# The phase stage of a two-layer network on one core: a batch's tail placed inside the next batch's work, and the normalisation after the stage moved into it

**Profiler page.** How to read it: one execution, slowest core, us unless ns; L and a number is a source line. 1 busy time by engine, 2 the same in 40 slices (tenths; PEclk the granted TensorE clock), 3 DMA queues, 4 the chain that set the end, 5 groups by cost and what they waited for, 6 DMA issues and landing times. The chain is left out here.

```text
span 5387.6 us, 72176 instructions
## 1 busy us (share of the span) xinstructions
PE 4725.5 (88%) x28132; PEld 3108.0 (58%) x28132; DVE 3304.6 (61%) x3937; ACT 2124.8 (39%) x3450; POOL 1122.3 (21%) x848
## 2 busy tenths in 40 slices
PE   5879999999999755599997778774999999979999
PEld 3512222222222144488886334434899999968888
DVE  5578888888888344322222687775677676644443
ACT  1037777776677501122222434332222222223332
POOL 1432112222211020244442000000233333310000
PEclk9979999999999875799998889886999999989999
DMA  6543454443444184443433101109645444455543
GB/s 215 184 68 56 62 86 78 66 78 67 76 70 70 46 309 147 130 81 81 86 79 91 59 24 47 47 26 316 136 100 99 99 99 98 97 157 181 175 177 129
DMA packets 470402, 578.35 MB, mean 107 GB/s; under 512 B 32032, under 2 KB 384672, under 8 KB 461728
## 3 DMA queue, kind: packets, MB, share of 16 engines
q1 hardware_dynamic: 262816, 399.15, 28.6%
q10 hardware_dynamic: 182784, 142.62, 11.2%
q0 software_dynamic: 24576, 33.57, 3.8%
HBM read 297.23 MB, written 227.67 MB: 97 GB/s over the span
## 5 line engine op out<-in xcount | busy, mean ns | idle before, releaser
L743 DVE TENSOR_REDUCE att_nmx<-att_s 128x1 f32<-128x1024 f32 x1024 | 1204.9, 1219 | 230.9 <-PE att_s L653 227.6
L729 ACT ACTIVATE att_pt<-att_sT 128x512 f32<-128x512 f32 x2048 | 1058.9, 603 | 470.2 <-PE att_sT L670 469.6
L653 PE MATMUL att_s<-att_KT,att_QT 96*128 96x512 bf16 x2048 | 790.1, 390 | 48.1 <-DMA att_KT<-att_hi 38.0
L670 PE MATMUL att_sT<-att_QT,att_KT 128*128 128x512 bf16 x2048 | 778.2, 383 | 6.1 <-ACT att_pt L729 6.1
L1895 POOL TENSOR_TENSOR sl_lg<-sl_lg,sl_sm 128x512 f32<-128x512 f32 x256 | 319.5, 1269 | 1498.6 <-DVE sl_sm L2033 1498.6
L670 PEld LDWEIGHTS att_sT<-att_QT,att_KT 128*128 128x128 bf16 x2048 | 197.6, 97 | 650.1 <-ACT att_pt L729 466.9
L684 PE MATMUL att_o<-att_pt,att_va 128*32 128x512 f32 x4096 | 553.4, 607 | 0.0
L1906 PE MATMUL sl_lp<-sl_phi,sl_xT 128*128 (+1 forms) x4160 | 491.0, 277 | 36.5 <-DMA sl_xT<-xnT 22.8
L1906 PEld LDWEIGHTS sl_lp<-sl_phi,sl_xT 128*128 128x128 f32 x4160 | 478.4, 193 | 43.5 <-issue 43.5
L2146 PE MATMUL cb_op<-cb_y,cb_exT 128*128 128x256 f32 x2048 | 485.5, 380 | 0.0
L1944 PE MATMUL sl_acc<-sl_lg,sl_xn 128*128 128x128 f32 x4096 | 478.3, 275 | 0.0
(11 more groups left out here) (217 smaller groups left out, 6075.3 us busy)
## 6 DMA issues: line engine op xcount, KB each, us to landing
lg<-sl_raw ACTq DMA_DIRECT2D x128, 512.0 KB, 6.0
cb_ex<-lg SPq DMA_DIRECT2D x64, 1024.0 KB, 5.9
xnT<-n_xnT ACTq DMA_DIRECT2D x48, 512.0 KB, 5.5
n_x<-x SPq DMA_DIRECT2D x18, 1024.0 KB, 10.2
sl_w<-in_L_ffn_W SPq DMA_DIRECT2D x68, 256.0 KB, 3.5
qk<-qkv_turned ACTq DMA_DIRECT2D x64, 256.0 KB, 3.2
att_qin<-qk SPq DMA_DIRECT2D x64, 256.0 KB, 9.1
xn<-n_xn ACTq DMA_DIRECT2D x16, 1024.0 KB, 9.6
```

Source lines behind the costliest of these rows:

```text
L653: ins = pe.matmul(s[i % 2][:, c, :], QT[n % NB][0:ROWS, h, t * P:(t + 1) * P], KT[n % NB][0:ROWS, h, c * 512:(c + 1) * 512], start=True, s ...
L670: pe.matmul(sT[:, idx % 3, :], KT[g % NB][:, h, kt * P:(kt + 1) * P], QT[g % NB][:, h, step // 4 * 512:(step // 4 + 1) * 512], start=True, ...
L729: act.activation(pt[:, step % 2, h, c, :], sT[:, idx % 3, :], ACT.Exp, scale=HD ** -0.5).then_inc(exp_done, 1)
L743: dve.tensor_reduce(nmx[n % 2][:, t, h:h + 1], s[i % 2][:].rearrange("p c k -> p (c k)"), AX.X, ALU.max, negate=True).then_inc(freed, 1)
```

**Timings so far.**

| what | us |
|---|---|
| measured time, median of 3 (lowest to highest) | 5393.15 (5390.27 to 5396.76) |
| span of the profiled execution | 5387.6 |
| PE, DVE, ACT, POOL busy in the span | 4725.5, 3304.6, 2124.8, 1122.3 |
| the chain that ended last, over its recorded part: PE | 10% of the span |

**Task.**

```python
x = x + _L0_attn_ref(_layernorm(x), ...)     # attention
x = x + _L0_ffn_ref(_layernorm(x), ...)      # routed experts
x = x + _L1_attn_ref(_layernorm(x), ...)     # the phase stage
x = x + _L1_ffn_ref(_layernorm(x), ...)      # soft slots, soft combine

def _L1_attn_ref(x, pos_phases, ...):
    pos_cos, pos_sin = cos(pos_phases[:L]), sin(pos_phases[:L])
    pos_values = x @ Wpv + bpv
    pos_ret = (pos_cos * cumsum(pos_cos * pos_values) + pos_sin * cumsum(pos_sin * pos_values)) / sqrtD
    key_ph = tanh(x @ Wk + bk) * pi
    key_cos, key_sin = cos(key_ph), sin(key_ph)
    kv_values = x @ Wkv + bkv
    gh = gelu(concatenate([x, shift1(x)]) @ Wg1 + bg1)
    gates = sigmoid(gh @ Wg2 + bg2)
    kv_mem_cos = cumsum(shift1(key_cos) * kv_values * gates)
    kv_mem_sin = cumsum(shift1(key_sin) * kv_values * gates)
    gate_cumsum = maximum(cumsum(gates), 1.0)
    kv_ret = (key_cos * kv_mem_cos + key_sin * kv_mem_sin) / (sqrt(gate_cumsum) * sqrtD)
    bw = softmax(gelu(x @ Wb1 + bb1) @ Wb2 + bb2)
    blended = bw[..., 0:1] * pos_ret + bw[..., 1:2] * kv_ret
    return x + layernorm(blended, ln_g, ln_b) @ Wo + bo
```

**Patch.**

`phases` is written out for all eight batches instead of looping. In pass `p` the tail of batch `p - 1` (mean, centring, outputs, variance) is issued between pieces of batch `p`: on VectorE the centring comes after the first half's rotation, the scaling of the outputs after the first half's running sums. The running sums write over their own input. The PSUM slots (X, Y, Z, W) are given to products by a fixed list. The third `normalise` is gone from the program: its statistics, scaling (now on ScalarE), transposes and stores are done per batch on the output rows while they are still on the chip, and `soft_slots` reads the new arrays `xn3` and `xnT3`. Small bias vectors come as one packed array, the loads of the stage are put in another order, and the residual rows have two buffers. Some calls that choose the ScalarE function table ahead are added. The diff, cut to its core, with added lines save at the end:

```diff
--- before.py
+++ after.py
+def phases(nc, xnT_d, x_d, ppT_d, cols_d, wpv, wk, wkv, wg1, wb1, wo, ident_d, out_d, xn3_d, xnT3_d):
...
+    SPREAD = {"wo": "Z", "mean": "Z", "outA": "W", "outB": "X", "var": "Y", "k1": "Z", "gh0": "Y", "kv1": "Z", "pv1": "W",
+              "gh1": "X", "bh": "Y", "trA": "W", "trB": "Y", "gate": "Z", "z": "X", "k0": "W", "kv0": "X", "pv0": "Y"}
+    FIRST = {"pv0": "W", "k0": "Y"}
+    def products_of(p):
+        if p < 0:
+            return [("pv0", 0), ("gh0", 0), ("wo", 0), ("gh1", 0), ("bh", 0), ("gate", 0), ("z", 0), ("k0", 0), ("kv0", 0)]
+        last, here, ahead = p >= 1, p < B, p + 1 < B
+        return ([(n, p - 1) for n in ("mean", "outA", "outB", "var") if last] + [("k1", p)] * here
+                + [("gh0", p + 1)] * ahead + [(n, p) for n in ("kv1", "pv1") if here]
+                + [(n, p + 1) for n in ("gh1", "bh") if ahead] + [(n, p - 1) for n in ("trA", "trB") if last]
+                + [(n, p + 1) for n in ("gate", "z", "k0", "kv0", "pv0") if ahead])
+    bank, turn_of, taken_so_far = {}, {}, {"X": 0, "Y": 0, "Z": 0, "W": 0}
+    for p in range(-1, B + 1):
+        for product in products_of(p):
+            s = FIRST.get(product[0], SPREAD[product[0]]) if p < 0 else SPREAD[product[0]]
+            bank[product], turn_of[product] = s, taken_so_far[s]
+            taken_so_far[s] += 1
...
+                def channels_in(p):
+                    if p >= 2:
+                        arrived(sp, ("pv1", p - 2))
+                    for k in range(KD):
+                        sp.dma_start(xT[p % 2][:, k, 1:], xnT_d[k, :, p * T:(p + 1) * T]).then_inc(x_in[p % 2], 16)
...
+                channels_in(0)
+                sp.dma_start(wpv_s[:], by_k(wpv)).then_inc(main_in, 16)
+                sp.dma_start(wg1_s[:], by_k(wg1)).then_inc(front_in, 16)
+                sp.dma_start(col[:], cols_d).then_inc(col_in, 16)
+                sp.dma_start(cosP[:], by_k(ppT_d)).then_inc(pp_in, 16)
+                sp.dma_start(wb1_s[:], by_k(wb1)).then_inc(front_in, 16)
+                sp.dma_start(wo_s[:], by_k(wo)).then_inc(wo_in, 16)
+                sp.dma_start(wk_s[:], by_k(wk)).then_inc(main_in, 16)
+                sp.dma_start(wkv_s[:], by_k(wkv)).then_inc(main_in, 16)
+                channels_in(1)
+                residual_in(0)
+                sp.dma_start(ident[:], ident_d).then_inc(ident_in, 16)
+                for p in range(B + 1):
+                    if p >= 1:
+                        gone(sp, ("outA", p - 1))
+                        gone(sp, ("outB", p - 1))
+                        sp.dma_start(rows(out_d, p - 1), base[(p - 1) % 2][:]).then_inc(x3_stored, 16)
+                    if 1 <= p < B:
+                        residual_in(p)
+                    if p >= 1:
+                        sp.wait_ge(xn_ready, FLOOR + p)
+                        sp.dma_start(rows(xn3_d, p - 1), xn[:]).then_inc(xn_stored, 16)
+                    if p + 2 < B:
+                        channels_in(p + 2)
+                    if p >= 1:
+                        gone(sp, ("trA", p - 1))
+                        gone(sp, ("trB", p - 1))
...
+                def outputs(name, p):
...
+                def turn(name, p):
+                    room((name, p))
+                    if name == "trA":
+                        pe.wait_ge(xn_ready, FLOOR + p + 1)
+                    q = ps[bank[name, p]]
+                    for k in range(KD):
+                        for t in range(4):
+                            tt = (name == "trB") * 4 + t
+                            ins = pe.transpose(q[:, k, t * P:(t + 1) * P], xn[:, tt, k * P:(k + 1) * P], ident[:])
+                    ins.then_inc(made[bank[name, p]], 1)
...
+                for p in range(B + 1):
+                    if p >= 1:
+                        mean(p - 1)
+                        outputs("outA", p - 1)
+                        outputs("outB", p - 1)
+                        variance(p - 1)
+                    if p < B:
+                        projected("k1", p)
+                    if p + 1 < B:
+                        pe.wait_ge(x_in[(p + 1) % 2], FLOOR + 32 * ((p + 1) // 2 + 1))
+                        hidden(0, p + 1)
+                    if p < B:
+                        projected("kv1", p)
+                        projected("pv1", p)
+                    if p + 1 < B:
+                        hidden(1, p + 1)
+                        branch(p + 1)
+                    if p >= 1:
+                        turn("trA", p - 1)
+                        turn("trB", p - 1)
+                    if p + 1 < B:
+                        gate(p + 1)
+                        blend(p + 1)
+                        projected("k0", p + 1)
+                        projected("kv0", p + 1)
+                        projected("pv0", p + 1)
...
+                def keys(mo, p):
+                    u = 2 * p + mo
+                    name = f"k{mo}"
+                    arrived(act, (name, p))
+                    if p >= 1:
+                        act.wait_ge(kv_turned, FLOOR + u - 1)
+                    act.activation(ks[mo][:, 1:], flat[bank[name, p]], ACT.Tanh, bias=column(BK + mo)
+                                   ).then_inc(freed[bank[name, p]], 1)
+                    gone(act, (name, p))
+                    act.activation(kc[mo][:, 1:], ks[mo][:, 1:], ACT.Abs).then_inc(absed, 1)
+                    act.wait_ge(absed, FLOOR + u + 1)
+                    act.activation(ks[mo][:, 1:], ks[mo][:, 1:], ACT.Sin, scale=PI_IN)
+                    act.activation(kc[mo][:, 1:], kc[mo][:, 1:], ACT.Sin, scale=-PI_IN, bias=half_pi[:, 0:1]
+                                   ).then_inc(k_ready, 1)
...
+                def norm_deviation(p):
+                    act.wait_ge(var_ready, FLOOR + p + 1)
+                    act.activation(nrstd[:], mv[:, :, 1], ACT.Sqrt, bias=eps[:, 0:1]).then_inc(ndev_ready, 1)
+                def normal(p):
+                    act.wait_ge(nmr_ready, FLOOR + p + 1)
+                    if p >= 1:
+                        act.wait_ge(xn_stored, FLOOR + 16 * p)
+                        gone(act, ("trB", p - 1))
+                    for t in range(NT):
+                        ins = act.activation(xn[:, t, :], base[p % 2][:, t, :], ACT.Identity, bias=nmr[:, t:t + 1],
+                                             scale=nrstd[:, t:t + 1])
+                    ins.then_inc(xn_ready, 1)
+                def take_turned(p):
+                    if p >= 1:
+                        act.wait_ge(xnT_stored, FLOOR + 32 * p)
+                    for half, name in enumerate(("trA", "trB")):
+                        arrived(act, (name, p))
+                        act.activation(xnT[:, :, half * 512:(half + 1) * 512], ps[bank[name, p]][:], ACT.Copy
...
+                for p in range(B + 1):
+                    if p >= 1:
+                        squares(p - 1)
+                        deviation(p - 1)
+                    if p < B:
+                        act.preload_act_table_set("silu_and_others")
+                        keys(1, p)
+                    if p + 1 < B:
+                        front("gh0", p + 1)
+                    if p >= 1:
+                        norm_deviation(p - 1)
+                        normal(p - 1)
+                    if p + 1 < B:
+                        front("gh1", p + 1)
+                        front("bh", p + 1)
+                    if p >= 1:
+                        take_turned(p - 1)
+                    if p + 1 < B:
+                        gates(p + 1)
+                        shares(p + 1)
+                        act.preload_act_table_set("natural_log_exp_and_others")
+                        roots(p + 1)
+                        act.preload_act_table_set("silu_and_others")
+                        keys(0, p + 1)
...
+                def scan_positions(mo, p):
+                    gone(dve, (f"pv{mo}", p))
+                    dve.tensor_tensor_scan(pa[:], ones[:], pa[:], 0.0, ALU.mult, ALU.add)
+                    dve.tensor_tensor_scan(pb[:], ones[:], pb[:], 0.0, ALU.mult, ALU.add).then_inc(pos_scanned, 1)
+                def scan_keys(mo, p):
+                    dve.wait_ge(m_ready, FLOOR + 2 * p + mo + 1)
+                    dve.tensor_tensor_scan(ka[:], ones[:], ka[:], 0.0, ALU.mult, ALU.add)
+                    dve.tensor_tensor_scan(kb[:], ones[:], kb[:], 0.0, ALU.mult, ALU.add).then_inc(kv_scanned, 1)
+                def turn_back(mo, p):
+                    u = 2 * p + mo
+                    dve.wait_ge(pos_scanned, FLOOR + u + 1)
+                    dve.tensor_tensor(pa[:], cosP[:, mo, :], pa[:], ALU.mult)
+                    dve.tensor_tensor(pb[:], sinP[:, mo, :], pb[:], ALU.mult).then_inc(pos_turned, 1)
+                    dve.wait_ge(kv_scanned, FLOOR + u + 1)
+                    dve.tensor_tensor(ka[:], kc[mo][:, 1:], ka[:], ALU.mult)
+                    dve.tensor_tensor(kb[:], ks[mo][:, 1:], kb[:], ALU.mult).then_inc(kv_turned, 1)
...
```

(153 more changed lines are left out.)

453 lines of the change are left out of this document (211 added, 242 removed).

**Outcome.** Change in run time: -3.2%.

The changed kernel takes 5215.03 us (5212.35 to 5225.51) where the kernel before, on the same chips, takes 5391.71 us: a ratio of 0.9678 with a 95% interval of 0.9664 to 0.9692, 176.7 us less. It lies 0.03 us inside the lower edge of the forecast range of 5215 to 5295 us; the likeliest case had been 5248 us.

The account below looks back on a forecast made before the run. No engine was taken as the limit before, but a chain inside each batch; VectorE would become it. Savings of 92 + 81 - 25 + 5 = 153 us, 145 kept, gave 5248 us, range 5215 to 5295.

Parts of the forecast that it names:

- The waits are filled and VectorE becomes the limit at 63.6 us of work a turn: Phase stage: the next batch's work fills TensorE's and VectorE's waits; VectorE, busy 59.9 of 78.5 us, becomes the limit.
- Some 3 us a turn are lost to PSUM slots and hand-overs, so 67 us a turn: Phase stage: PSUM slots and a few hand-overs still cost some 3 us beyond VectorE's 63.6 us, giving 67 us.
- Over eight turns 92 us: Phase stage: 11.5 us saved in each of eight turns, 92 us in all.
- Of the 80.7 us of the separate normalisation about 25 come back: End of stage: 80.7 us go; about 25 return through the last batch's bare statistics, scaling, transposes, stores and output tail.
- The start of the stage gains some 5 us: Start of the phase stage: reordered loads and earlier position scans may gain some 5 us.
- 8 us withheld: Whole sum: of 153 us only 145 kept, as interleaving on three in-order engines rarely closes fully.
- the 145 us forecast: Whole kernel: the saving kept from a sum of 153 us, for a predicted time of 5248 us.

**Why the prediction was right, and where its sizes were off.**

The main cause of the 176.7 us is that each batch's chain of mean, centring, squares, variance and deviation no longer leaves VectorE idle, so that a turn of the phase stage costs VectorE's own work and little more. With the changed order undone alone (the whole tail ahead of the next batch on three engines, all else kept) the kernel took 5360.8 us instead of 5215.0, and a turn, from the blend that closes one batch to the next, 85.3 us instead of 63.6 to 68.3. With the loop of the old kernel written out alone it took 5390.1 us, no change.

- *The waits are filled and VectorE becomes the limit at 63.6 us of work a turn.* Right. It is busy 64.1 of 64.5 us in steady turns where it had been 59.9 of 78.5. The shortest turns with a next batch in them are 63.6 us. With two more multiplications a turn (2.3 us) five of seven turns went to 65.8 or 65.9 us, and with the gate sum of the next batch moved behind the centring all turns but one took 63.6 or 63.7 us, at 5209.3 us. Of what VectorE had waited for before, the prediction named only the deviation, 39.3 us in seven turns; the next batch's main products had cost it 48.3 us and the mean 24.2 us, and the new order filled these too.
- *Some 3 us a turn are lost to PSUM slots and hand-overs, so 67 us a turn.* The direction was right, the term too big: the first six turns average 65.1 us, 1.5 us over VectorE's work. What was lost wasn't in the slots. In these turns VectorE waited 6.8 us for the second deviation, that of the folded normalisation, which ScalarE makes behind the gelu of a TensorE product, and 1.2 us for the gates. The long turns, 68.3 and twice 65.5 us, are those with a wait for that deviation, of 4.1, 1.3 and 1.4 us. TensorE stands close behind: one more product on it (3.4 us) lengthened these turns by 3.3 us on average, although it still waited 2.6 us a turn for the blended tile, because VectorE then waited for what comes behind TensorE. With the gate sum and its weighting moved ahead of the step that needs the second deviation, VectorE waited for neither, and the same six turns averaged 63.8 us.
- *Over eight turns 92 us.* The seven intervals from store to store gave 100.8 us, 14.4 us each instead of 11.5.
- *Of the 80.7 us of the separate normalisation about 25 come back.* Too many: from the last store of output rows to the first load of the soft slots there are 20.1 us instead of 87.5, 67.4 saved, so 13.3 came back. The bare last tail had been counted among what comes back, though the kernel before had it bare too. With the normalisation alone put back as a stage the kernel took 5276.0 us, 61 us more.
- *The start of the stage gains some 5 us.* 6.7 us to the first store; no run tells the loads from the scans.
- *8 us withheld, as interleaving on in-order engines rarely closes fully.* It did close: VectorE waits 3.6 us in 300.

The sum of the sizes: 8.8 us too little for the turns, 11.4 for the end, 1.7 for the start, and 8 withheld, 29.9 us, which is the whole way from the 145 us forecast to the 174.9 us of the stage. The mechanism was right, but every size erred to the same side; that the median still falls into the forecast range is luck, with two of its four runs below 5215 us.

**What to carry to other kernels.**

When a turn is a chain through several engines and none is full, add up the operations of the busiest engine. Here that sum, 63.6 us, and not the sum of the waits, told what a turn could fall to, and an order that leaves this engine no wait on its own batch came within 1.5 us of it. Then look for the step at which the engine still waits, and move work of its own ahead of it: here some 4 us, the gate sum and its weighting, took the stage from 589.2 to 581.3 us. Before giving work to an engine that is idle, check that it doesn't read through what the full engine needs: here 4.3 of the 4.6 us a turn that were given away came back. And when the busiest engine is relieved, look at the next one: with the centring taken off VectorE, TensorE was busy 298.1 of 300 us and a turn rose from 63.6 to 64.8 us.

**What the runs showed of the hardware.**

- GpSimd and VectorE held each other up when both read two tiles of SBUF: a scan of VectorE took 4.38 instead of 2.26 us, a product of VectorE 3.38 instead of 1.22, and a product of GpSimd 4.25 us where its sum, beside work of VectorE that reads PSUM, took 2.35. Of the 4.6 us a turn that four operations moved to GpSimd had taken off VectorE 4.3 came back, and with longer waits for ScalarE on top the kernel took 5235.2 us, 20 us more than the changed one. The Trainium skill, GPSIMD Engine Reference, section "Key points", says that GpSimd shares its SBUF interfaces with VectorE and contends with its instructions that have two SBUF inputs; the trace agrees (4.38 against 2.26 us).
- TensorE's granted clock fell from 1.00 (2.4 GHz) to a mean of 0.55 (most of the stretch at 1.2 GHz) in a turn while it was busy without a gap: this came during the second of two sets of 32 one-column records, which took 6.36 instead of 3.63 us, and the next product took 6.01 instead of 3.6 us. The last wait before it, 0.3 us, lay 27 us back. The Trainium skill, TensorE: Matmul & The Clock Gate, section "Loop structure matters more than you think", ties staying at the higher clock to the loop nest and to waits in it; here it fell with no wait in front. So a busy TensorE can still be at 1.2 GHz. What took the clock down stays open: with the same records spread among 256-column products TensorE ran at 1.2 GHz from their beginning (0.50 to 0.52), but there a wait of 3.4 us stood right in front.
